# First layer of eight experts by Strassen's scheme over pairs of hidden tiles, beside the plain block product

## The edit

Two hidden tiles (a pair) and two halves of the tokens (314 each, padded to 628) and two halves of K form a 2 by 2 block product, which is made with 7 block products in place of 8. ("x" operands are slices of the tokens as they are, "s" are four sums and differences of them, made once; "b" are the weight blocks as they are, "t" four sums and differences, made for every pair.) VectorE joins the seven products to the four results (`u2`, `u3`, `z21`, `z_b`), partly with the accumulation in PSUM. The high parts of `h` move from VectorE to ScalarE. The first two pairs of the first expert keep the plain product (`classic`). Weights are loaded per pair, first and second layer apart, 0.5 MB each. The second layer's 10 blocks of the pair before are put between the 7 products. All engines now work by `step(e, q)`, with q from 0 to 7. The bias of the output layer is loaded after the four token sums have been split, into the same memory.

```diff
-CW = 512
-CH = HID // CW
-TC = CW // P
+QP = HT // 2
+QW = 2 * P
 NP = N + 1
-HALVES = ((0, 314), (314, 312))
-UNITS = 2 * HT
-PIECES = DK + TC
+HW = 314
+NT = 2 * HW
+HALVES = ((0, HW), (HW, HW))
+CLASSIC = 2
+FRONT_PIECES = 6
...
+w1_raw = sb(ctx, "w1_raw", [P, 2, DK, QW])
+w2_raw = sb(ctx, "w2_raw", [P, 2, 2, D])
+wb_hi = [sb(ctx, f"wb_hi{s}", [P, 4, 2, P], F32R) for s in range(2)]
+wb_lo = [sb(ctx, f"wb_lo{s}", [P, 4, 2, P], F32R) for s in range(2)]
+w2_hi = [sb(ctx, "w2_hi0", [P, 2, D], F32R)]
+w2_lo = [sb(ctx, "w2_lo0", [P, 2, D], F32R)]
...
+t_raw = sb(ctx, "t_raw", [P, 4, 2, P])
+wt_hi = [sb(ctx, f"wt_hi{s}", [P, 4, 2, P], F32R) for s in range(2)]
+wt_lo = [sb(ctx, f"wt_lo{s}", [P, 4, 2, P], F32R) for s in range(2)]
+s_hi = sb(ctx, "s_hi", [P, 4, 2, HW], F32R)
+s_lo = sb(ctx, "s_lo", [P, 4, 2, HW], F32R)
+b2_all = sb(ctx, "b2_all", [P, E * D])
+b2_bc = b2_all[0:TB, :].rearrange("p (e d) -> p e d", e=E)
+s_raw = b2_all[:, 0:4 * 2 * HW].rearrange("p (s k n) -> p s k n", s=4, k=2)
+p1_sb = sb(ctx, "p1_sb", [P, HW])
+u2 = sb(ctx, "u2", [P, HW])
+u3 = sb(ctx, "u3", [P, HW])
+z21 = sb(ctx, "z21", [P, HW])
+z_b = sb(ctx, "z_b", [P, NT])
+e_neg_t = z_b[0:7, 0:N]
+g = sb(ctx, "g", [P, 2, NT])
+h_hi = [sb(ctx, f"h_hi{s}", [P, 2, NT], F32R) for s in range(2)]
+h_lo = [sb(ctx, f"h_lo{s}", [P, 2, NT], F32R) for s in range(2)]
...
+    def load_w1(e, q):
+        sp.dma_start(w1_raw[:, q % 2, :, :], w1_v[bass.ds(e, 1), :, :, q * QW:(q + 1) * QW]
+                     .rearrange("e p k n -> p (e k) n")).then_inc(w1_in[q % 2], 16)
+    def load_w2(e, q):
+        sp.dma_start(w2_raw[:, q % 2, :, :], w2_v[bass.ds(e, 1), :, 2 * q:2 * q + 2, :]
+                     .rearrange("e p t n -> p (e t) n")).then_inc(w2_in[q % 2], 16)
...
     sp.wait_ge(router_done, 2)
-    load_chunk(0, 1)
+    sp.wait_ge(front_ready, 2)
+    load_w1(0, 2)
+    sp.wait_ge(s_lo_ready, 4)
     for rows, n in zip(PARTS, (WIDE, TB - WIDE)):
-        sp.dma_start(b2_bc[rows, :, :].rearrange("p e d -> p (e d)"),
-                     b2.rearrange("e d -> (e d)").partition_broadcast(n)).then_inc(b2_in, 16)
-    for c in (2, 3):
-        sp.wait_ge(w_ready, PIECES * (c - 1))
-        load_chunk(0, c)
+        sp.dma_start(b2_all[rows, :], b2.rearrange("e d -> (e d)").partition_broadcast(n)).then_inc(b2_in, 16)
+    sp.wait_ge(front_ready, FRONT_PIECES)
+    load_w1(0, 3)
+    load_w2(0, 2)
+    for q in range(4, QP):
+        sp.wait_ge(w1_ready, 3 * (q - 3))
+        load_w1(0, q)
+        sp.wait_ge(w2_ready, q - 3)
+        load_w2(0, q - 1)
     with sp.Fori(1, E) as e:
-        for c in range(CH):
-            sp.wait_ge(w_ready, e * (CH * PIECES) + PIECES * (c - 1))
-            load_chunk(e, c)
+        for q in range(QP):
+            sp.wait_ge(w1_ready, e * (3 * QP) + 3 * (q - 3))
+            load_w1(e, q)
+            sp.wait_ge(w2_ready, e * QP + (q - 3))
+            if q == 0:
+                load_w2(e - 1, QP - 1)
+            else:
+                load_w2(e, q - 1)
+    sp.wait_ge(w2_ready, QP * E - 3)
+    load_w2(E - 1, QP - 1)
...
+    def transposed_raw(*blocks):
+        for i in blocks:
+            b = i % NB
+            act.wait_ge(xt_ready, i + 1)
+            act.activation(xt_raw[:, :, b * TB:(b + 1) * TB],
+                           r_ps[:, TP_BANK[i], 0:DK * TB].rearrange("p (k n) -> p k n", k=DK),
+                           ACT.Copy).then_inc(xt_raw_ready, 1)
...
+    transposed_raw(NB, NB + 1, NB + 2)
     transposed_hi(NB + 3, NB + 4)
+    transposed_raw(NB + 3, NB + 4)
...
+    def hidden_hi(e, q, part):
+        pair = e * (3 * QP) + 3 * q
+        tile, cols = ((0, slice(0, HW)), (0, slice(HW, NT)), (1, slice(0, NT)))[part]
+        act.wait_ge(gelu_done, pair + part + 1)
+        act.activation(h_hi[q % 2][:, tile, cols], g[:, tile, cols], ACT.Copy).then_inc(h_hi_ready, 1)
+    def hidden_slot_free(e, q):
+        if q == 0:
+            act.wait_ge(l2_done, e * (QP - 1))
+        elif q == 1:
+            act.wait_ge(y_done, e * NB)
+        else:
+            act.wait_ge(l2_done, e * (QP - 1) + q - 1)
+    def tile_b(e, q, classic=False):
+        pair = e * (3 * QP) + 3 * q
+        if classic:
+            act.wait_ge(classic_done, 4 * q + 4)
+            act.activation(g[:, 1, HW:NT], r_ps[:, (4 * q + 3) % 3, 0:HW], ACT.Gelu,
+                           bias=b1_now[:, 2 * q + 1:2 * q + 2]).then_inc(gelu_done, 1)
+        else:
+            act.wait_ge(c12_ready, e * QP + q - 1)
+            act.wait_ge(h_ready, pair)
+            act.activation(g[:, 1, :], z_b[:], ACT.Gelu,
+                           bias=b1_now[:, 2 * q + 1:2 * q + 2]).then_inc(gelu_done, 1)
+        hidden_hi(e, q, 2)
+    def weights_hi(e, q):
+        s = q % 2
+        pair = e * (3 * QP) + 3 * (q - 2)
+        act.wait_ge(w1_in[s], e * (16 * QP // 2) + 16 * (q // 2 + 1))
+        act.activation(wb_hi[s][:, 0:2, :, :], columns(w1_raw[:, s, :, :], 0), ACT.Copy).then_inc(w1_hi_ready, 1)
+        act.activation(wb_hi[s][:, 3, :, :], w1_raw[:, s, 2:4, P:QW], ACT.Copy).then_inc(w1_hi_ready, 1)
+        act.wait_ge(t_ready, pair + 3)
+        act.activation(wt_hi[s][:], t_raw[:], ACT.Copy).then_inc(w1_hi_ready, 1)
...
+    def step(e, q, last=False):
+        pair = e * (3 * QP) + 3 * q
+        done = e * QP + q - 1
+        if q == 0:
+            tile_b(e - 1, QP - 1)
+            act.wait_ge(gelu_done, pair)
+            act.activation(b1_now[:], b1_sb[:, bass.ds(e * HT, HT)], ACT.Copy).then_inc(b1_ready, 1)
+        else:
+            tile_b(e, q - 1, classic=isinstance(e, int) and e == 0 and q == CLASSIC)
+        act.wait_ge(p_done[1], done)
+        if not (isinstance(e, int) and e == 0 and q == CLASSIC):
+            act.wait_ge(u2_ready, e * QP + q - 2)
+        act.activation(p1_sb[:], r_ps[:, 0, 0:HW], ACT.Copy).then_inc(p1_copied, 1)
+        if not last:
+            if isinstance(e, int) and e == 0 and q == CLASSIC:
+                act.wait_ge(classic_done, 8)
+            else:
+                act.wait_ge(p_done[3], e * QP + q - 2)
+            if q < QP - 1:
+                weights_hi(e, q + 1)
+            else:
+                weights_hi(e + 1, 0)
+        act.wait_ge(p_done[2], done)
         act.wait_ge(b1_ready, e + 1)
+        act.wait_ge(h_ready, e * (3 * QP) + 3 * (q - 1) + 1)
+        act.activation(g[:, 0, 0:HW], r_ps[:, 0, 0:HW], ACT.Gelu,
+                       bias=b1_now[:, 2 * q:2 * q + 1]).then_inc(gelu_done, 1)
+        hidden_slot_free(e, q)
+        hidden_hi(e, q, 0)
+        output_weights_hi(e, q)
+        act.wait_ge(c21_ready, done)
+        act.wait_ge(h_ready, e * (3 * QP) + 3 * (q - 1) + 2)
+        act.activation(g[:, 0, HW:NT], z21[:], ACT.Gelu,
+                       bias=b1_now[:, 2 * q:2 * q + 1]).then_inc(gelu_done, 1)
+        hidden_hi(e, q, 1)
     act.activation(b1_now[:], b1_sb[:, 0:HT], ACT.Copy).then_inc(b1_ready, 1)
...
+    a11, a12 = xt_raw[:, 0:2, 0:HW], xt_raw[:, 2:4, 0:HW]
+    a21, a22 = xt_raw[:, 0:2, HW:NT], xt_raw[:, 2:4, HW:NT]
+    def token_sums():
+        dve.wait_ge(xt_raw_ready, NB)
+        dve.tensor_tensor(s_raw[:, 0, :, :], a21, a22, ALU.add).then_inc(s_ready, 1)
+        dve.tensor_tensor(s_raw[:, 1, :, :], a11, a21, ALU.subtract).then_inc(s_ready, 1)
+        dve.wait_ge(s_ready, 1)
+        dve.tensor_tensor(s_raw[:, 2, :, :], s_raw[:, 0, :, :], a11, ALU.subtract).then_inc(s_ready, 1)
+        dve.wait_ge(s_ready, 3)
+        dve.tensor_tensor(s_raw[:, 3, :, :], a12, s_raw[:, 2, :, :], ALU.subtract).then_inc(s_ready, 1)
...
+    def hidden_lo(e, q, part):
+        tile, cols = ((0, slice(0, HW)), (0, slice(HW, NT)), (1, slice(0, NT)))[part]
+        dve.wait_ge(h_hi_ready, e * (3 * QP) + 3 * q + part + 1)
+        dve.tensor_tensor(h_lo[q % 2][:, tile, cols], g[:, tile, cols],
+                          h_hi[q % 2][:, tile, cols].bitcast(F32), ALU.subtract).then_inc(h_ready, 1)
+    def weight_differences(e, q):
+        s = q % 2
+        dve.wait_ge(w1_in[s], e * (16 * QP // 2) + 16 * (q // 2 + 1))
+        if not (isinstance(e, int) and e == 0 and q == CLASSIC):
+            dve.wait_ge(w1_ready, e * (3 * QP) + 3 * (q - 2))
+        dve.tensor_tensor(t_raw[:, 0:2, :, :], columns(w1_raw[:, s, :, :], 1),
+                          w1_raw[:, s, 0:2, :].rearrange("p k (f n) -> p f k n", f=2),
+                          ALU.subtract).then_inc(t_ready, 1)
+    def weight_sum(e, q):
+        s = q % 2
+        dve.wait_ge(t_ready, e * (3 * QP) + 3 * (q - 2) + 1)
+        dve.tensor_tensor(t_raw[:, 2, :, :], t_raw[:, 1, :, :], w1_raw[:, s, 0:2, 0:P], ALU.add).then_inc(t_ready, 1)
+    def weight_rest(e, q):
+        s = q % 2
+        dve.wait_ge(t_ready, e * (3 * QP) + 3 * (q - 2) + 2)
+        dve.tensor_tensor(t_raw[:, 3, :, :], w1_raw[:, s, 2:4, 0:P], t_raw[:, 2, :, :],
+                          ALU.subtract).then_inc(t_ready, 1)
+    def weights_lo_part(e, q, part):
+        s = q % 2
+        dve.wait_ge(w1_hi_ready, e * (3 * QP) + 3 * (q - 2) + part + 1)
```

(285 more changed lines are left out.)

133 lines of the change are left out of this document (66 added, 67 removed).

## The computation

```python
x = x + gnn(_layernorm(x, axis=-1), edge_index, ...)          # 625 nodes x 512
z = _layernorm(x, axis=-1)                                     # flat_x, 625 x 512
h = jnp.einsum('nd,edh->neh', flat_x, w1) + b1[None]           # E = 8, hidden width 2048
h = jax.nn.gelu(h, approximate=False)
y = jnp.einsum('neh,ehd->ned', h, w2) + b2[None]
out = jnp.einsum('ned,ne->nd', y, leaf_probs)                  # added to x
```

## Where the time went without the edit

| | |
|---|---|
| time, median of 3 (lowest to highest) | 1019.67 us (1018.87 to 1020.8) |
| profiled execution: its time, its span | 1019.88 us, 1018.0 us |
| granted TensorE clock, mean | 0.998 |
| PE busy | 999.2 us, 98% |
| PEld (weight loads) busy | 897.0 us, 88% |
| DVE busy | 517.5 us, 51% |
| ACT busy | 335.9 us, 33% |
| POOL busy | 16.6 us, 2% |
| chain of waits, share of the span | PE 87%, DVE 8%, DMA 2% |
| copy of `b1_now` at each new expert, 7 times | 230.9 us first, 896.9 us last |
| L785, add of `y_ps` into `acc`, 125x512 | 750 ns mean, 40 times |
| L770, add of the output bias into `acc`, 125x512 | 746 ns mean, 40 times |

### Profiler output for the unedited kernel

How to read it: one execution, slowest core, us unless ns; L and a number is a source line. 1 busy time by engine, 2 the same in 40 slices (tenths; PEclk the granted TensorE clock), 3 DMA queues, 4 the chain that set the end, 5 groups by cost and what they waited for, 6 DMA issues and landing times.

```text
span 1018.0 us, 14802 instructions
## 1 busy us (share of the span) xinstructions
PE 999.2 (98%) x5665; PEld 897.0 (88%) x5665; DVE 517.5 (51%) x1165; ACT 335.9 (33%) x631; POOL 16.6 (2%) x32
## 2 busy tenths in 40 slices
PE   9979899999999999999999999999999999999998
PEld 8777788998998998989998998998998998998996
DVE  8898654445445534454444534554444534554443
ACT  7463333323323323333323323333323323323321
POOL 1000500000000000000000000000000000000000
PEclk9999999999999999999999999999999999999999
DMA  4400091222222222111222222222111222222001
GB/s 96 117 1 1 5 276 51 82 83 83 83 83 84 82 82 82 58 57 51 81 82 82 82 82 82 82 82 82 70 40 57 81 82 82 82 82 82 1 0 50
DMA packets 37370, 74.02 MB, mean 73 GB/s; under 512 B 2188, under 2 KB 2316, under 8 KB 37221
## 3 DMA queue, kind: packets, MB, share of 16 engines
q1 hardware_dynamic: 37346, 73.70, 21.5%
HBM read 72.41 MB, written 1.28 MB: 72 GB/s over the span
## 4 chain that ended last, share of the span: by engine, by line
PE 87%; DVE 8%; DMA 2%; POOL 1%; issue 1%; ACT 0%; SPq 0%; POOLq 0%; ACTq 0%; DVEq 0%
PE y_ps L799 15%; PE y_ps L797 14%; PE y_ps L798 14%; PE r_ps L798 14%; PE r_ps L797 14%; PE r_ps L799 14%; DVE oh_src L514 2%; DMA w_raw<-in_w 2%; DVE oh_dst L518 1%; POOL w_lo L305 1%; DVE count L569 0%; DVE ex_sl L547 0%; DVE acc L785 0%; DVE hg_lo L559 0%; DVE stats L598 0%
## 5 line engine op out<-in xcount | busy, mean ns | idle before, releaser
L463 ACT ACTIVATE g<-r_ps,b_now 128x314 f32<-128x314 f32 (+1 forms) x256 | 133.4, 522 | 601.2 <-PE r_ps L799 601.2
L798 PE MATMUL r_ps<-xt_lo,w_hi 128*128 128x314 f32 (+1 forms) x1024 | 316.1, 309 | 0.0
L797 PE MATMUL r_ps<-xt_hi,w_hi 128*128 128x314 f32 (+1 forms) x1024 | 314.6, 307 | 0.5 <-ACT g L463 0.5
L799 PE MATMUL r_ps<-xt_hi,w_lo 128*128 128x314 f32 (+1 forms) x1024 | 312.7, 305 | 0.0
L758 DVE CAST h_hi<-g 128x314 fp32r<-128x314 f32 (+1 forms) x256 | 82.9, 324 | 451.6 <-ACT g L463 451.6
L799 PE MATMUL y_ps<-w_hi,h_lo 128*125 128x512 f32 x640 | 252.6, 395 | 0.0
L797 PE MATMUL y_ps<-w_hi,h_hi 128*125 128x512 f32 x640 | 251.9, 394 | 0.1
L798 PE MATMUL y_ps<-w_lo,h_hi 128*125 128x512 f32 x640 | 250.8, 392 | 0.0
L797 PEld LDWEIGHTS r_ps<-xt_hi,w_hi 128*128 128x128 f32 x1024 | 193.2, 189 | 6.1 <-ACT g L463 0.8
L798 PEld LDWEIGHTS r_ps<-xt_lo,w_hi 128*128 128x128 f32 x1024 | 193.5, 189 | 5.3
L799 PEld LDWEIGHTS r_ps<-xt_hi,w_lo 128*128 128x128 f32 x1024 | 193.3, 189 | 0.0
(11 more groups left out here) (112 smaller groups left out, 312.2 us busy)
## 6 DMA issues: line engine op xcount, KB each, us to landing
w_raw<-in_w SPq DMA_DIRECT2D x64, 1024.0 KB, 7.0
b_bc<-in_b SPq DMA_DIRECT2D x1, 1920.0 KB
acc<-in_x SPq DMA_DIRECT2D x1, 1200.0 KB
out_x<-acc SPq DMA_DIRECT2D x5, 240.0 KB
w_raw<-in_w_gnn SPq DMA_DIRECT2D x1, 1024.0 KB, 11.0
xn<-in_a_vec SPq DMA_DIRECT2D x2, 240.0 KB
xn<-in_b_w SPq DMA_DIRECT2D x1, 240.0 KB
b_bc<-in_b SPq DMA_DIRECT2D x1, 80.0 KB
```

Source lines behind the costliest of these rows:

```text
L463: act.activation(g[:, j % 2, n0:n0 + nw], r_ps[:, u % 3, 0:nw], ACT.Gelu, bias=b1_now[:, j:j + 1]).then_inc(gelu_done, 1)
L797: pe.matmul(out_ap, lhs[0], rhs[0], start=start, stop=False)
L798: pe.matmul(out_ap, lhs[0], rhs[1], start=False, stop=False)
L799: return pe.matmul(out_ap, lhs[1], rhs[0], start=False, stop=stop)
```

## A guess before measuring

TensorE, issuing back to back, was taken to bound the expert stage by its matmul count times their pace. 1019.7 us less 49 saved plus 5 lost outside the loop gave 975 us, with 968 to 987 in 8 of 10 cases.

## Timing with the edit

The edit saved 4.7% of the run time.

The changed kernel takes 972.13 us (970.81 to 973.08, four runs) against 1020.23 us (1018.87 to 1020.96, four runs) of the kernel before on the same chip: a ratio of 0.9529, 95% interval 0.9513 to 0.9546. That is 48.1 us less; 975 were forecast, with 968 to 987 as the range.

A forecast was written before the change was run, and what follows sets the result against it.

The forecast's parts named there:

- The gain per step: Expert stage, TensorE: 42 first-layer matmuls of 314 columns take 6.1 us instead of 6.9; 0.8 us a pair, 49 us over 62.
- VectorE was forecast at 10.2 us a step: Expert loop: 15 operations per pair, 9.3 us, plus 0.9 for adds of `acc`; 78% busy in a 13.1 us step.
- 7.2 were forecast: Expert loop: ScalarE has about 7.2 us of work per pair.
- The cost per column: VectorE operations: 485 ns for 314 columns and 685 for 512, about 1 ns a column above 150.
- Each join ends more than a microsecond before TensorE wants it.: Expert loop: second-layer blocks between products hide VectorE's joins, also at q = 0, so no waiting in the loop.
- the strongest way to the other side: Expert loop: VectorE's in-order joins and weight parts outlast the step, 14.3 us instead of 13.1, ending at 1045; slower overall 0.04.
- The losses outside the loop: Before and after the expert loop: router delay about 2 us, late weights perhaps 1, exposed end about 2; 5 us added.
- Delay ahead of the experts: Before the experts: five more copies of transposed tokens on ScalarE, near 0.6 us each, delay the router by about 2 us.
- The late load of weights: Outside the loop: output layer's bias is loaded later, ahead of weights VectorE then waits for; perhaps 1 us.
- The end: After the loop: last second tile passes join, Gelu and both parts before its outputs; about 2 us exposed.

## Afterwards

### Why the prediction was right

A step here is one pair of hidden tiles: the seven products of the first layer, with ten blocks of the second layer between them. A join is an addition on VectorE that makes a result out of products.

**The main cause.** The kernel is faster because TensorE, which is busy 98% of the span before and after, has 42 first-layer matmuls of 314 columns in a step where it had 24 of 314 and 24 of 312, and in the 62 steps it waits only once, 0.9 us. A step went from 13.875 to 13.04 us, and 62 of them take 51.7 us off the span, which became 47.8 us shorter. With one product made twice, 48 matmuls again, the step was 13.91 us and the kernel took 1023.8 us against 972.1: the whole gain hangs on those six matmuls.

**The gain per step, sized at 0.8 us and 49 us in all, was 5% low.** The step saved 0.833 us, 51.7 in all. More than half of what is missing is rounding: the matmuls' paces that the prediction had read (1.75 us for twelve of 314 columns, 1.72 for twelve of 312) give 6.94 less 6.13, 0.815 us in a step and 50.5 in all. The rest is the pace in the products: by the starts from 200 to 940 us a matmul takes 0.1453 us in the mean, where 1.75 / 12 is 0.1458.

**VectorE was forecast at 10.2 us a step, and to hold no one up; right in what follows, 7% high in size.** Between 200 and 940 us it was busy 539.34 of 740 us, 9.5 us a step. The durations of the same instructions add up to 579 us, 10.2 a step, as forecast; but instructions on VectorE start before the one in front has ended by its record: 0.48 us long, the next start 0.40 us later. For the same reason ScalarE was busy 6.8 us a step where 7.2 were forecast. The cost per column was well read: about 1 ns above 150 gives 1.2 us for 1024 columns, and 1220 to 1226 ns were measured. The Trainium skill ("VectorE: DVE Perf Modes", the section on the TRN2 errata) states (N + 151) / 0.96 ns for the addition of two float32 tensors of N columns, which makes an estimate of 1224 ns here; by that rule, the trace agrees. That VectorE has room was shown by giving it two more instructions, 2.35 us by their record, in each step: it was 87% busy, the kernel took 972.6 us, and the only new wait of TensorE was one of 1.1 us in the first step.

**"Each join ends more than a microsecond before TensorE wants it."** It held in 61 of the 62 steps, with 2.3 to 6.1 us in a usual step and 1.7 at the least, where an expert begins. It failed in the first step, where the weights came late: product 5 waited 0.9 us there. It is this step of the prediction on which most hung: with the second-layer blocks behind the products and not between them the kernel took 1052.5 us, 32 us more than before the change, with the last product waiting in each of the 62 steps. That is the scheme's danger, and of the size of the 1045 us that the prediction gave as the strongest way to the other side (its 62 steps of 14.3 us in place of 13.1 come to 1049). But the prediction looked for it in a VectorE that is too slow over the step, which was not near: what counts is where in the step a join is wanted. That the step then took 14.35 us, nearly its 14.3, is chance.

**The losses outside the loop were put at 5 us; they were 3.8.** Delay ahead of the experts: 2 us forecast for five more copies on ScalarE, 2.6 measured, but 1.4 of them were not the copies' own time. They made TensorE wait 1.66 us where it had waited 1.24, and after it the granted clock fell to 0.50 for 12 matmuls, which came 0.262 us apart in place of 0.146; the prediction had nothing of this, so that the copies alone were put too high, and the 2 us came near by luck. With one copy moved so that the wait was 1.21 us the clock stayed at 1.00 and the span was 2.4 us shorter (1.9 by the medians of the times). (The Trainium skill, "TensorE: Matmul & The Clock Gate", Part 1, says that the clock is 1.2 or 2.4 GHz by how busy the engine has been; the trace agrees, with 0.50 and 1.00 of full speed.) The late load of weights: 1 us forecast, 0.9 measured, though VectorE itself waited 9.9 us for it. The end: 2 us forecast, 1.6 measured. Not in the prediction: a wait of 0.5 us in the kernel before is gone, and 0.8 us come back at the end, most of them since the stores are spread over the last blocks.

The gain was put 3 us too low and the loss 1 us too high, and both errors lie on the same side. The sum 1019.7 - 49 + 5 is 975.7 and was written as 975, and the kernel before was 0.6 us slower in this comparison (1020.2) than in the runs that the forecast started from, so 972.1 came for 975.

### What to carry to other kernels

Where TensorE is busy without a gap, a scheme that trades a matmul for additions on an engine with room pays what the matmuls cost by their starts, and no more: count them, take the pace from two starts, multiply. Whether it pays at all is decided by the order: write down for each join when it can end and when its product wants it, and put other matmuls between them until every one has a margin. Around the loop, look at what additional small work does to the waits of TensorE just before a dense stretch.

### What the runs showed of the hardware

- A wait of TensorE of 1.64 to 1.66 us ahead of dense matmuls went with a granted clock of 0.50 behind it in four traces of four (0.50 to 0.56 in the lowest 2 us); behind a wait of 1.21 or 1.24 us in the same place it stayed at 1.00 in two of two. The cost was 1.4 us, as much as three times the wait's own growth. What lies between was not measured.
- A wait of TensorE costs more than its row says: with the second-layer blocks behind the products one wait was 0.76 us in its row and 1.0 us by the starts, since the row counts from the modelled end of the matmul before, and the first one behind the wait is followed 0.25 us later in place of 0.146.
- VectorE starts a queued instruction about 0.08 us before the record of the one in front ends; sums of durations overstate its work, here by 7%.
- Twice the DMA issues at half the size (128 of 512 KB, median 3.7 us to landing, against 64 of 1024 KB and 7.0 us) cost nothing that shows in the loop: with as many matmuls as before, a step took 13.91 us for 13.875.
